# Another order of the same operations on each engine, in a fused attention and convolution kernel

**Profile.** One profiled execution on the slowest core, in us unless ns is written; L12 is line 12 of the kernel. 1 busy time (PEld: TensorE's weight loads), 2 busy tenths in 40 slices (PEclk: granted clock), 3 DMA queues, 4 the chain that ended last, 5 costly groups with the idle time before them and its releaser, 6 DMA issues.

```text
span 1848.6 us, 66753 instructions
## 1 busy us (share of the span) xinstructions
PE 1687.9 (91%) x28150; PEld 1309.1 (71%) x28150; DVE 1299.1 (70%) x3496; ACT 1137.4 (62%) x2219; POOL 1211.4 (66%) x772
## 2 busy tenths in 40 slices
PE   3889999999999899999999999999999999999974
PEld 2567777777777677767777777777777777777764
DVE  5567777677777667767777777777777777777741
ACT  3466666656576565656666666666666666666631
POOL 1266676667676666756776767767777677677762
PEclk7789999999999899989999999999999999999987
DMA  3046756566566557566667566766766766666665
GB/s 98 19 115 163 182 154 174 154 167 164 151 180 174 150 149 181 150 154 159 173 167 181 157 168 163 183 175 170 183 173 173 181 169 169 179 170 177 177 165 132
DMA packets 132687, 296.89 MB, mean 161 GB/s; under 512 B 39587, under 2 KB 89094, under 8 KB 132262
## 3 DMA queue, kind: packets, MB, share of 16 engines
q1 hardware_dynamic: 132390, 292.62, 60.9%
HBM read 50.46 MB, written 31.46 MB: 44 GB/s over the span
## 4 chain that ended last, share of the span: by engine, by line
PE 49%; SPq 14%; DMA 12%; POOL 10%; DVE 6%; issue 5%; ACT 3%; POOLq 0%; DVEq 0%; ACTq 0%
PE psum L1266 16%; DMA out<-x 8%; POOL v_low L966 6%; PE psum L1076 5%; SPq L362 5%; SPq L360 4%; PE psum L1213 3%; PE psum L1034 3%; DMA v_low<-v_low 2%; POOL v L953 2%; PE psum L1122 2%; PE psum L1022 2%; PE psum L1215 2%; PE psum L1214 2%; PE psum L1164 2%
## 5 line engine op out<-in xcount | busy, mean ns | idle before, releaser
L966 POOL TENSOR_TENSOR v_low<-v,v_a 96x1536 f32<-96x1536 f32 x96 | 335.3, 3492 | 33.4 <-ACT v_a L570 17.8
L976 POOL TENSOR_TENSOR x<-x,leaky 96x768 f32<-96x768 f32 x96 | 173.6, 1808 | 263.2 <-ACT leaky L561 263.2
L953 POOL TENSOR_TENSOR v<-y 96x384 f32<-96x384 f32 x96 | 155.0, 1615 | 258.5 <-DVE y L778 258.5
L1266 PE MATMUL psum<-v_a,w_a 128*96 128x384 f32 x1152 | 292.4, 363 | 28.8 <-DMA v_c<-v_low 23.1
L1266 PE MATMUL psum<-v_b,w_b 128*96 128x384 f32 x1152 | 268.4, 342 | 0.2 <-issue 0.2
L521 ACT ACTIVATE e_sb<-psum 128x768 f32<-128x768 f32 x192 | 145.1, 808 | 185.9 <-PE psum L1151 185.9
L1266 PEld LDWEIGHTS psum<-v_a,w_a 128*96 128x96 f32 x1152 | 171.1, 166 | 61.3 <-issue 28.1
L697 DVE TENSOR_REDUCE row_max<-psum 128x12 f32<-128x768 f32 x192 | 181.4, 951 | 44.2 <-PE psum L1076 43.3
L658 DVE TENSOR_TENSOR xn_l<-psum,xn_h 96x384 f16<-96x384 f32 x192 | 105.6, 550 | 144.5 <-ACT xn_h L465 144.4
L1266 PEld LDWEIGHTS psum<-v_b,w_b 128*96 128x96 f32 x1152 | 189.8, 165 | 17.5 <-issue 0.4
L452 ACT ACTIVATE xn_t<-psum,shift,rstd 128x96 f32<-128x96 f32 x576 | 195.8, 434 | 4.3 <-POOL shift L924 2.0
(11 more groups left out here) (122 smaller groups left out, 4394.1 us busy)
## 6 DMA issues: line engine op xcount, KB each, us to landing
v_b<-v_a SPq DMA_DIRECT2D x96, 720.0 KB, 6.0
x_in<-in_x SPq DMA_DIRECT2D x96, 288.0 KB, 3.2
out<-x SPq DMA_DIRECT2D x96, 288.0 KB, 4.7
v_a<-v_low SPq DMA_DIRECT2D x96, 240.0 KB, 6.3
v_b<-v_low SPq DMA_DIRECT2D x96, 240.0 KB, 6.5
v_c<-v_low SPq DMA_DIRECT2D x96, 240.0 KB, 5.2
v_c<-v_low SPq DMA_DIRECT2D x96, 216.0 KB, 4.9
r_sum<-kept SPq DMA_DIRECT2D x96, 192.0 KB
```

The costliest lines, as they stand in the source:

```text
L953: nc.gpsimd.tensor_tensor(inner[:, :, 1], y[:, :, 2:W + 2:2], y[:, :, 1:W + 1:2], ALU.add)
L966: nc.gpsimd.tensor_tensor(v_low[:, s % PAIR, 1:ROWS + 1, :], v[:, :, :], v_a[0:C, s % Y_SLOTS, 1:ROWS + 1, :].bitcast(F32), ALU.subtract). ...
L976: nc.gpsimd.tensor_tensor(x2_s[:, :], x2_s[:, :], leaky[:, :], ALU.add).then_inc(add_done, 1)
L1266: mm = nc.tensor.matmul(bank(BK_CONV2[piece], slice(0, C), slice(0, HALF)), weights, rhs, start=(m == 0), stop=(m == 6))
```

**Old kernel.**

- median time, three runs: 1851.29 us
- the profiled execution's own time: 1850.38 us
- its span in the trace: 1848.6 us
- mean granted TensorE clock: 0.952 of full speed
- busy share: TensorE: 91%
- busy share: VectorE: 70%
- busy share: GpSimd: 66%
- busy share: ScalarE: 62%
- mean DMA rate: 161 GB/s

**Task.**

```python
xn = (xw - mu) / jnp.sqrt(var + EPS) * ln_w              # windows of 8 x 8 tokens, C = 96
qkv = xn @ qkv_w.T + qkv_b                               # 4 heads of 16
scores = jnp.einsum('bhnd,bhmd->bhnm', q, k) / jnp.sqrt(jnp.float32(QD)) + bias
attn = jax.nn.softmax(scores, axis=-1)
o = jnp.einsum('bhnm,bhmd->bhnd', attn, v)
...
x = x + (o @ proj_w.T + proj_b)                          # back in image layout
y = conv1x1(x, cw1) + cb1                                # C -> 2C
a, b = jnp.split(y, 2, axis=1)
y = a * jax.nn.sigmoid(b)
yp = jnp.pad(y, ((0, 0), (0, 0), (1, 1), (1, 1)), mode='edge')
y = conv3x3(yp, cw2) + cb2
y = jnp.where(y >= 0, y, 0.1 * y)
return x + y
```

**Patch.** Every engine's list in `body` is put in another order, `BEHIND` and the PSUM banks are assigned anew to suit it, and the waits move to where the new order and the new banks need them. Operations, shapes and transfers stay as they are. The new order was sorted with longer times assumed for the store, the stack, x's low part and v's low part. Left out below are waits on the engines that moved from one step to a neighbouring one.

```diff
 
-        BK_T1, BK_T2 = (4, 6), (1, 4)
-        BK_Q, BK_K, BK_V = 3, 2, 0
-        BK_S, BK_ST = (0, 4), (0, 2)
-        BK_SUM, BK_PV = 1, 3
-        BK_PROJ = (5, 7)
-        BK_C1_B, BK_C1_A = (1, 7), (5, 7)
-        BK_CONV2 = (2, 0, 6, 5)
-        BK_MT = 6
+        BK_T1, BK_T2 = (4, 7), (7, 0)
+        BK_Q, BK_K, BK_V = 0, 6, 5
+        BK_S, BK_ST = (2, 0), (2, 0)
+        BK_SUM, BK_PV = 1, 6
+        BK_PROJ = (6, 5)
+        BK_C1_B, BK_C1_A = (0, 5), (1, 7)
+        BK_CONV2 = (7, 3, 2, 6)
+        BK_MT = 4
 
         BEHIND = dict(
-            ldx=0, T1=2, bn=3, aggr=3, var=3, rstd=2, shift=2, norm0=2, T2_0=3, xnh0=2, xnl0=4, norm1=2,
-            T2_1=3, xnh1=2, xnl1=4, QKh=4, QKl=4, V=4, qh=3, kh=3, ql=4, kl=5, khead=5, qheadh=3, qheadl=3,
-            vh=3, Sb0=4, St0=4, max0=5, STb0=4, STt0=4, exp0=4, Sb1=4, St1=4, max1=5, STb1=4, STt1=5, exp1=4,
-            MT=4, mc=3, mx=3, STd=5, SUM=5, PV=5, recip=5, rk=3, rs=3, on=6, oh=6, ol=6, projh=6, projl=6,
-            x2=7, x2h=5, x2l=5, C1b_0=6, C1a_0=7, gate0=5, y0=7, C1b_1=6, C1a_1=7, gate1=5, y1=7, side=7,
-            tA=7, tB=6, ya=6, ylow=6, halh=5, hall=6, stk=7, cv0=9, cv1=9, cv2=9, cv3=9, m1=8, u=10, oe=10,
-            w=10, oo=10, lr=8, add=8, st=8)
-        LONGEST = 10
+            ldx=0, T1=3, bn=3, aggr=3, var=3, rstd=1, shift=1, norm0=2, T2_0=3, xnh0=3, xnl0=3, norm1=2,
+            T2_1=3, xnh1=3, xnl1=3, QKh=4, QKl=4, V=4, qh=3, kh=3, ql=4, kl=4, khead=4, qheadh=4, qheadl=2,
+            vh=3, Sb0=4, St0=4, max0=4, STb0=5, STt0=5, exp0=4, Sb1=4, St1=4, max1=4, STb1=4, STt1=5, exp1=4,
+            MT=4, mc=4, mx=3, STd=5, SUM=5, PV=5, recip=5, rk=3, rs=3, on=6, oh=6, ol=6, projh=6, projl=6,
+            x2=6, x2h=6, x2l=4, C1b_0=6, C1a_0=6, gate0=6, y0=7, C1b_1=6, C1a_1=6, gate1=6, y1=7, side=7,
+            tA=7, tB=4, ya=6, ylow=5, halh=5, hall=5, stk=7, cv0=9, cv1=9, cv2=9, cv3=9, m1=9, u=9, oe=9, w=9,
+            oo=9, lr=9, add=7, st=8)
+        LONGEST = 9
 
         bias_loaded, index_loaded, w_loaded = sem("bias_loaded"), sem("index_loaded"), sem("w_loaded")
...
 
             def body(turn, phase):
...
                 load_x(turn, phase)
                 spread_reciprocals(turn, phase)
+                halos_of_v_low(turn, phase)
 
             iterations(sp, body)
...
 
             def body(turn, phase):
+                x2_high(turn, phase)
+                plane1_out(turn, phase)
+                maximum_columns(turn, phase)
+                xn_high(turn, phase, 1)
+                q_by_head(turn, phase)
+                xn_high(turn, phase, 0)
+                gates(turn, phase, 0)
+                gates(turn, phase, 1)
+                leaky_relu(turn, phase)
                 exponential(turn, phase, 1)
                 exponential(turn, phase, 0)
                 k_high(turn, phase)
                 q_high(turn, phase)
                 v_out(turn, phase)
                 v_high(turn, phase)
+                normalise(turn, phase, 1)
                 normalise(turn, phase, 0)
-                normalise(turn, phase, 1)
-                x2_high(turn, phase)
-                plane1_out(turn, phase)
-                maximum_columns(turn, phase)
-                xn_high(turn, phase, 0)
-                q_by_head(turn, phase)
-                xn_high(turn, phase, 1)
-                gates(turn, phase, 0)
-                leaky_relu(turn, phase)
-                gates(turn, phase, 1)
 
             iterations(act, body)
...
 
             def body(turn, phase):
+                gated(turn, phase, 0)
+                gated(turn, phase, 1)
+                sides(turn, phase)
+                o_normal(turn, phase)
+                o_high(turn, phase)
+                outer_planes(turn, phase)
+                o_low(turn, phase)
+                not_first(statistics, "bn", turn, phase)
+                not_first(aggregate, "aggr", turn, phase)
+                not_first(variance, "var", turn, phase)
                 k_by_head(turn, phase)
                 k_low(turn, phase)
-                residual(turn, phase)
-                maximum(turn, phase, 0)
-                maximum(turn, phase, 1)
-                xn_low(turn, phase, 0)
-                even_part(turn, phase)
-                odd_part(turn, phase)
-                xn_low(turn, phase, 1)
-                even(turn, phase)
-                odd(turn, phase)
-                o_normal(turn, phase)
-                o_high(turn, phase)
-                not_first(statistics, "bn", turn, phase)
-                not_first(aggregate, "aggr", turn, phase)
-                o_low(turn, phase)
-                gated(turn, phase, 1)
-                gated(turn, phase, 0)
-                sides(turn, phase)
-                not_first(variance, "var", turn, phase)
-                outer_planes(turn, phase)
                 reciprocal(turn, phase)
                 q_low(turn, phase)
+                maximum(turn, phase, 0)
+                residual(turn, phase)
+                maximum(turn, phase, 1)
+                even_part(turn, phase)
+                even(turn, phase)
+                xn_low(turn, phase, 1)
+                odd_part(turn, phase)
+                xn_low(turn, phase, 0)
+                odd(turn, phase)
 
             iterations(dve, body)
...
 
             def body(turn, phase):
-                inner_planes(turn, phase)
                 not_first(inverse_deviation, "rstd", turn, phase)
                 not_first(mean_shift, "shift", turn, phase)
                 v_low_part(turn, phase)
                 x2_low(turn, phase)
                 q_low_by_head(turn, phase)
                 add_out(turn, phase)
+                inner_planes(turn, phase)
 
             iterations(pool, body)
...
@@ -1000,8 +1001,8 @@
                 s = strip(turn, phase, BEHIND["T1"])
                 if not there(s):
                     return
-                after(pe, even_done, s - 7)
-                after(pe, xn_l_done[1], s - 1)
+                after(pe, xn_l_done[0], s - 1)
+                after(pe, y_done[1], s - 4)
                 i = slot(phase, BEHIND["T1"])
                 pe.wait_ge(x_loaded[i], 16 * uses(turn, phase, BEHIND["T1"]))
...
@@ -1042,6 +1044,7 @@
                 if not there(s):
                     return
                 after(pe, exp_done[1], s - 1)
+                after(pe, o_n_done, s - 2)
                 q_and_k_of(wqkv_h, xn_h[:, :], True, False)
                 q_and_k_of(wqkv_l, xn_h[:, :], False, False)
 
...
@@ -1085,11 +1087,9 @@
                 if not there(s):
                     return
                 if j == 0:
-                    after(pe, r_sum_done, s - 1)
-                    after(pe, v_sb_done, s)
+                    after(pe, exp_done[0], s - 1)
                 if j == 1:
-                    after(pe, norm_done[0], s + 1)
-                    after(pe, x2_done, s - 2)
+                    after(pe, q_l_done, s)
                 if isinstance(s, int) and s == 0:
                     pe.wait_ge(bias_spread, 16 * (2 * 2 + 2))
...
@@ -1111,11 +1112,9 @@
                 s = strip(turn, phase, BEHIND[f"STb{j}"])
                 if not there(s):
                     return
-                if j == 0:
-                    after(pe, gate_done[0], s - 2)
-                    after(pe, even_part_done, s - 5)
                 if j == 1:
-                    after(pe, o_n_done, s - 1)
+                    after(pe, xn_l_done[1], s + 1)
+                    after(pe, y_done[0], s - 2)
                 if isinstance(s, int) and s == 0:
                     pe.wait_ge(bias_spread, 16 * (2 * 2 + 2))
                 for pair in range(2):
...
@@ -1247,19 +1251,15 @@
                 if not there(s):
                     return
                 if piece == 0:
-                    after(pe, k_l_done, s + 5)
-                    after(pe, m1_done, s - 1)
-                if piece == 1:
+                    after(pe, norm_done[1], s + 6)
+                    after(pe, y_done[1], s + 2)
+                if piece == 2:
                     after(pe, max_done[0], s + 5)
-                    after(pe, even_part_done, s - 1)
-                if piece == 2:
-                    after(pe, max_cols_done, s + 5)
-                    after(pe, even_done, s - 1)
+                    after(pe, odd_part_done, s - 1)
                 if piece == 3:
                     after(pe, odd_done, s - 1)
                     after(pe, x2_done, s + 3)
-                    after(pe, y_done[0], s + 2)
-                if piece == 0:
+                if piece == 2:
                     pe.wait_ge(v_a_full[s % Y_SLOTS], 16 * (s // Y_SLOTS + 1))
                     pe.wait_ge(stacked[s % Y_SLOTS], 16 * STACKS * (s // Y_SLOTS + 1))
                 for m, (weights, rhs) in enumerate(products((1, 0, 2, 3)[piece], s)):
...
             def body(turn, phase):
+                transposed_bias(turn, phase, 0)
+                scores_transposed(turn, phase, 0)
```

(52 more changed lines are left out.)

**Forecast.** The prediction took TensorE to bound the kernel; slower stretches running like the best would save 26 us in 400 to 800 us, and some two thirds, 17 us, with fill and drain unchanged, gave 1834 us, range 1800 to 1878 us.

**After the run.** The edit cost 2.1% of the run time.

The kernel with the new order takes 1887.57 us (median of 4 runs, 1885.52 to 1899.32) against 1851.33 us before; the ratio is 1.0208, with a 95% interval of 1.0165 to 1.0251. The profiled execution took 1899.32 us, the longest of the four, and its span is 1896.6 us, 48.0 us more than before's.

The account below looks back on a forecast made before the run.

Parts of the forecast that it names:

- two new waits: TensorE waiting for exponentials and for q's low part: 0.4 us of new waits in each of 96 strips, 38 us.
- wait for the exponentials: Before the query matmuls: only input transposes, 0.66 us, now cover the first half of the exponentials, half of 1.51 us.
- q's low part: At the second scores on TensorE: they now wait for q's low part on VectorE; priced within 0.4 us a strip.
- The residual and the store: Residual waits 1.88 us for the store, TensorE's scores 1.01 us for the residual; 17.0 us over the span, to gain slack.
- The wait for the stacked tiles: The convolution on TensorE waits for its stacked tiles, 23.1 us in six long waits; the new order gives slack.
- TensorE as the bound: TensorE bounds the kernel where the change acts: busy 385.52 of 400 us between 1200 and 1600 us.
- The 17 us: Whole kernel: expected gain, some two thirds of 26 us, also the whole of the residual's wait.
- 26 us: Stretch 400 to 800 us: shortening if it ran at the matmul rate of 1200 to 1600 us.
- The named way to be slower: TensorE's new waits: 38 us over 96 strips less 17 us gained, 1872 us; slower by over 0.2% had chance 0.34.

**Why the prediction was wrong.**

**The main cause.** The new list of GpSimd lets its add of the output (`add_out`) start 0.08 us ahead of VectorE's copy of y's two edge columns (`sides`), and the copy then takes 1.76 us in place of 0.17, until the add has ended; the outer planes (`outer_planes`) and the cast (`o_high`) wait for GpSimd's inner planes in the same way. In all, copy, cast, outer planes and the attention output's low part (`o_low`) take 4.43 us a strip, and took 2.39 before. They stand in the list that VectorE runs through between y and the masked keys (`k_by_head`), and the new order made that list part of the loop that sets the period: TensorE waits 79.3 us in all for the masked keys, and waited 2.8 us before. That it is the meeting with GpSimd's instructions that costs, runs showed from both sides. With the add moved behind the inner planes the copy took 0.18 us, but the low part then met the add and took 2.16 us in place of 0.54, and the kernel stayed at 1889.0 us. With the copy written as a reduction of one element, which runs beside the add in 0.17 us, the kernel took 1857.4 us, and the wait for the masked keys fell to 55.2 us; with the add cut into four instructions, all work done, 1833.7 us and 31.2 us; with an add of 16 of 768 columns, which leaves most of the last sum out, 1790.8 us in one run, and no such wait.

**The step that failed** is that TensorE would go on bounding the kernel under the new order, with no more to lose than two new waits. The prediction priced a wait for the exponentials and one for q's low part, and put VectorE's list from y to the masked keys at nothing, without a reason. It added that list up neither with the old durations nor with what GpSimd does beside it, although an order can change how long an instruction takes: in the old one GpSimd stood idle during the copy (4.88 us in one iteration near 1017 us). The runs showed in its place a list in which four instructions take 4.43 us a strip in place of 2.39, and a wait for the masked keys of 79.3 us in place of 2.8. That is also why the range, 1800 to 1878 us, did not reach the measured 1887.57 us.

**The residual and the store: right.** VectorE's wait for the store fell from 71.5 to 6.0 us, and TensorE's wait for the residual, 17.0 us, is gone. No run measured alone what that is worth, and in the kernel after it was outweighed. With the add of 16 columns, at 1790.8 us, VectorE waited 38.9 us for the store again and TensorE still not for the residual, so that the slack held at a faster pace too.

**The wait for the stacked tiles: read in the wrong place.** The prediction counted 23.1 us in six long waits among what the old order loses. Of these, 22.7 us lie after 1770 us, in the drain, where fewer and fewer strips are left to work on; after, it is 18.9 us in four, all in the drain.

**TensorE as the bound: right for the old order's best stretch, wrong for the new one.** From 1200 to 1600 us TensorE's busy time fell from 385.52 to 366.21 us: the loop through VectorE had become the bound. With the add of 16 columns, and so with that loop out of the way, the same order ran at 16.98 us an iteration, where the old order's median was 17.27 us. The 17 us that the prediction expected to gain were thus too few for an order without the new waits, as far as a run that leaves work out can show it. The sum behind them also took the clock for the order: it compared a stretch of 400 us at a granted clock of 0.94 with one at 1.00, by counts of matmuls. Of its 26 us, an estimated half, 385.52 - 372.03 = 13.5 us, was idle time of TensorE; the rest came with matmul records that took longer, 0.0600 us each against 0.0580.

**The named way to be slower: half right.** It put 1872 us on two new waits of TensorE, 0.4 us a strip. The wait of the query matmuls for the exponentials came true, 0.27 us in one iteration near 1010 us and 24.4 us in all, where it was 1.8 us before; the wait for q's low part, 0.8 us in all, did not. The dearest one, for the masked keys, was not named.

**What to carry to other kernels.**

Before a reordering is priced, write down for each VectorE instruction what GpSimd runs beside it in the new order, and don't take its duration from an order in which GpSimd was idle. An instruction that is longer than it was, with the same shape and no idle time before it, can be a wait that no semaphore names; look for one on the other engine that ends when it does. If such a meeting can't be moved away, cut the long GpSimd instruction in pieces or write VectorE's in a form that does not wait, and check which instruction inherits the wait.

**What the runs showed of the hardware.**

- Where GpSimd's instruction and one of these VectorE instructions meet, they take turns by whole instructions. The 16-element copy waited until an add of 1.80 us was over, and ended 0.03 to 0.04 us behind it in each of the 93 strips where they met; with the add in four it took 0.54 us. It works both ways: behind the outer planes the add took 2.52 us in place of 1.80. The Trainium skill, in "SBUF — State Buffer", section "SBUF: two separate sides", says that the port pair which the two engines share is an exclusive lock that one holds for the whole instruction while the other fully blocks; these durations agree.
- The form of the VectorE instruction decides whether it waits. Beside a running add the plain copy waited and the reduction of the same elements took 0.17 us; the product of PSUM with r_sum took 0.54 to 0.56 us in every strip, also beside the add. The Trainium skill, in "SBUF — State Buffer", section "Who interferes with whom", lists copies and casts as able to contend, instructions with two inputs in SBUF as contending with a GpSimd instruction that reads SBUF, and the reduction as never contending on this chip; here the copy, the cast, the outer planes and the low part waited, and the reduction did not.
- An instruction that waits in this way shows as busy, not as idle. VectorE's busy time rose by 193 us over the span with the same 3496 instructions, of which the four longer ones make 96 x 2.04 = 196 us, and the chain calls the copy's wait "issue".
- VectorE got its turn between two GpSimd instructions that stand one behind the other: with the add in four pieces (0.62 us each by the mean, 2.35 us for the group) the copy was over 0.62 us after the first piece began, 0.03 us behind its end.
